# Casting the next batch's inputs on GpSimd in place of ScalarE, adding the residual's bias earlier, and taking one head group's running sums ahead of a hidden-layer remainder on VectorE

## The chip, the cores and the metric

One core of one Trainium2 chip runs the whole kernel. The metric is the device time of one execution in microseconds (us). The engines have their own instruction streams and meet only at semaphores: TensorE (PE in the profile; PEld is its loading of weights), VectorE (DVE), ScalarE (ACT), GpSimd (POOL) and SyncE (SP), which here issues nearly all transfers.

## The reference, cut to what matters

A transformer layer with cross-attention over B = 16 batches, S = 256 rows, D = 512 features, H = 16 heads of 32, hidden width F = 2048, in fp32. Queries and keys share one weight. The scores are softmaxed twice: the first softmax gives a distance effect by a cumulative sum, which scales the scores for the second.

```python
q, k, v = proj(query, Wk, bk), proj(key, Wk, bk), proj(values, Wv, bv)
scores = einsum('bhqd,bhkd->bhqk', q, k) / sqrt(dk)
s1 = softmax(where(allow, scores, NEG)) * allow
dist_scores = sqrt(clip((sum(s1) - cumsum(s1)) * |i - j|, 0))
total_effect = clip(exp(dist_scores * -softplus(gammas)), 1e-5, 1e5)
attn = softmax(where(allow, scores * total_effect, NEG))
x = layer_norm(query + (attn @ v) @ Wo.T + bo, ln1_w, ln1_b)
x = layer_norm(x + relu(x @ W1.T + b1) @ W2.T + b2, ln2_w, ln2_b)
```

## The kernel before, in words

TensorE multiplies fp32 numbers in three passes (lines 227 to 229): every operand is held as a high part (a copy in the type fp32r, which rounds) and a low part (the number less its high part), and high times high, high times low and low times high are summed. So each operand costs a copy for the high part and a subtraction on VectorE for the low part. The activations of batch i are `x_raw` and `c_raw` (128 partitions x 1024 elements each), their high parts `x_hi` and `c_hi`, their low parts `x_lo` and `c_lo` (line 1270).

The work is a software pipeline written out by hand: after a beginning that covers batches 0 and 1 (`first`), a step runs for i = 2 to 15, and in it lie the attention of batch i, the rest of batch i-1's attention with its output projection and layer norm, and the hidden layer of batches i-2 and, at the step's end, i-1. Each engine's order inside a step is fixed by its own `step` function. A step has four parts, one for each group of four heads (c = 0 to 3). `now`, `last`, `ffn` and `done` say which batches exist, and `ahead` is true when batch i+1 exists, so for i = 2 to 14. `AHEAD` (batches 2 to 5) are the batches whose values were multiplied in the beginning; for the others TensorE makes them with `values(i, 0)` at the end of the step before and `values(i, 1)` inside the step.

What the change touches lies in the last part of a step (c = 3), with one exception:

- SyncE issues `x_raw` and `c_raw` of batch i+1 (lines 258 and 261), and later the rows of batch i into `u_sb` for the residual (line 413).
- ScalarE casts them: `x_high(i + 1)` (line 972) and `c_high(i + 1)` (line 976), between two copies of transposed attention (`turned`, line 920) and ahead of `first_exp(i, 3)` (line 890).
- VectorE finishes the masks and maxima of the scores (`mask_scores`, line 1310), makes the low parts of the inputs (line 1270), adds the hidden layer's result to its rows (`add_rows`, line 1423), makes the low part of the first pair of hidden units of batch i-1 (`hidden_low(i-1, 0)`, line 1417), and then takes the running sums of head group 3 (`running_sums(i, 3)`, lines 1322 to 1334).
- TensorE, in its order at the end of the step: `hidden(i-1, 0)`, `attend(i, 1)`, `queries_keys(i+1, 0)`, `hidden(i-1, 1)`, for batches outside AHEAD `values(i+1, 0)`, and `add_hidden(i-1, 0)`, which waits for the low part that `hidden_low(i-1, 0)` makes. ScalarE's `relu(i-1, 1)` waits for it too, since it overwrites its source.
- GpSimd has one instruction in a step, in the second part: `add_bias(i-1)` (line 1727), which adds the output bias to `u_sb` and waits for the maxima of head group 1 of batch i.

Of the kernel before, what the change touches and what calls it, by code (L numbers as in the profile page):

```python
# [20 lines left out]
def build(nc, x_rows, x_t, ctx_t, wk, bk, wv, bv, wo, bo, gammas, ln1_w, ln1_b,  # L21
          w1, b1, w2, b2, ln2_w, ln2_b, out):
    B, S, D = x_rows.shape
# [5 lines left out]
    NQ = D // P  # L29
# [33 lines left out]
    with ExitStack() as whole:  # L63
        def sem(name):
            return whole.enter_context(nc.semaphore(name))

        def tensor(name, shape, dt=F32, stack=whole):
            return stack.enter_context(nc.sbuf_tensor(name, shape, dt))
# [5 lines left out]
        with ExitStack() as loaded:  # L74
            wk_raw, wv_raw, wo_raw = (tensor(n, [P, KT, D], F32, loaded) for n in ("wk_raw", "wv_raw", "wo_raw"))
            x_raw, c_raw = (tensor(n, [P, KT, S], F32, loaded) for n in ("x_raw", "c_raw"))
# [25 lines left out]
        x_hi, c_hi = (tensor(n, [P, KT, S], F32R) for n in ("x_hi", "c_hi"))  # L102
# [43 lines left out]
        xraw_in = sem("xraw_in")  # L146
        craw_in = sem("craw_in")
        xrow_in = sem("xrow_in")
        xc_hi_ok = sem("xc_hi_ok")
# [14 lines left out]
        nm1_ok = sem("nm1_ok")  # L164
# [10 lines left out]
        nm2_ok = sem("nm2_ok")  # L175
# [678 lines left out]
        def _(act):  # L854
# [112 lines left out]
                    nc.scalar.activation(xt_hi[:, k], of[:, S * (k % 2):S * (k % 2) + S], ACT.Identity,  # L967
                                         bias=nb2_col[:, k:k + 1]).then_inc(xt_hi_ok, 1)

            def x_high(i):  # L970
                act.wait_ge(xraw_in, 16 * i + 16)
                nc.scalar.copy(x_hi[:], x_raw[:]).then_inc(xc_hi_ok, 1)

            def c_high(i):
                act.wait_ge(craw_in, 16 * i + 16)
                nc.scalar.copy(c_hi[:], c_raw[:]).then_inc(xc_hi_ok, 1)

            def relu(i, p):
                g = NP * i + p
                act.wait_ge(h_mm, g + 1)  # L980
                if p > 0 or i > 0:
                    act.wait_ge(h_lo_ok, g)
                else:
                    act.wait_ge(col_ok, 1)
                for r in range(2):
                    e = nc.scalar.activation(h_sb[:, r], h_bank[:, S * r:S * r + S], ACT.Relu,  # L986
                                             bias=b1_col[:, 2 * p + r:2 * p + r + 1])
                e.then_inc(h_ok, 1)
# [9 lines left out]
            def features(i, p):  # L998
                relu(i, p)
                hidden_high(i, p)  # L1000
# [98 lines left out]
            def step(i, now, last, ffn, done, ahead):  # L1099

                if last:
                    turned(i - 1, 2, 0)
                    effect(i - 1, 3)
                if ffn:
                    features(i - 2, 2)
                if last:
                    turned(i - 1, 2, 1)
                    turned(i - 1, 2, 2)
                if now:
                    first_exp(i, 0)  # L1110
                if now:
                    qk_copy(i, 1)
                if last:
                    reciprocals(i - 1, 2)
                    second_exp(i - 1, 3, 0)
                if ffn:
                    features(i - 2, 3)
                if last:
                    second_exp(i - 1, 3, 1)
                if done:  # L1120
                    deviation2(i - 3)
                if now and i not in AHEAD:
                    value_rows(i, 1)
                if last:
                    concat_high(i - 1, 2)


                if last:
                    turned(i - 1, 3, 0)
                if now:  # L1130
                    effect(i, 0)
                if ffn:
                    features(i - 2, 4)
                if last:
                    turned(i - 1, 3, 1)
                    turned(i - 1, 3, 2)
                if now:
                    first_exp(i, 1)
                    qk_copy(i, 2)
                if last:  # L1140
                    reciprocals(i - 1, 3)
                    concat_high(i - 1, 3)
                if now:
                    second_exp(i, 0, 0)
                if ffn:
                    features(i - 2, 5)
                if now:
                    second_exp(i, 0, 1)


                if now:
                    turned(i, 0, 0)
                    effect(i, 1)
                if ffn:
                    features(i - 2, 6)
                if now:
                    turned(i, 0, 1)
                if last:
                    deviation1(i - 1)
                if now:  # L1160
                    turned(i, 0, 2)
                    first_exp(i, 2)
                    qk_copy(i, 3)
                    second_exp(i, 1, 0)
                if ffn:
                    features(i - 2, 7)
                if now:
                    reciprocals(i, 0)
                    second_exp(i, 1, 1)
                if last:  # L1170
                    rows_high(i - 1, 0)


                if now:
                    turned(i, 1, 0)
                    concat_high(i, 0)
                    effect(i, 2)
                if last:
                    rows_high(i - 1, 1)
                if now:  # L1180
                    turned(i, 1, 1)
                if ahead:
                    x_high(i + 1)
                if now:
                    turned(i, 1, 2)
                if ahead:
                    c_high(i + 1)
                    first_exp(i, 3)
                if last:
                    features(i - 1, 0)  # L1190
                if now and not ahead:
                    first_exp(i, 3)
                    features(i - 1, 1)
                if now:
                    reciprocals(i, 1)
                    second_exp(i, 2, 0)
                if ahead:
                    qk_copy(i + 1, 0)
                if now:
                    second_exp(i, 2, 1)  # L1200
                if last and (ahead or not now):
                    features(i - 1, 1)
                if now:
                    concat_high(i, 1)
                if ahead and i + 1 not in AHEAD:
                    value_rows(i + 1, 0)
# [50 lines left out]
        def _(dve):  # L1257
# [162 lines left out]
            def add_rows(i):  # L1420
                dve.wait_ge(y_step, NP * i + NP)
                for t in range(RT):
                    nc.vector.tensor_tensor(rows[:, i % 2, t], y_bank[t][:], rows[:, i % 2, t], ALU.add).then_inc(y_ok, 1)
# [101 lines left out]
            def step(i, now, last, ffn, done, ahead):  # L1525
# [86 lines left out]
                    inputs_low(i + 1)  # L1612
                if ffn and i <= B:
                    add_rows(i - 2)
                if last:
                    hidden_low(i - 1, 0)
                if now:
                    running_sums(i, 3)
                if now and not ahead:
                    hidden_low(i - 1, 1)  # L1620
                if now:
                    concat(i, 1)
# [51 lines left out]
        def _(pool):  # L1674
# [7 lines left out]
            def inputs_high(i):  # L1682
                pool.wait_ge(xraw_in, 16 * i + 16)
                nc.gpsimd.tensor_copy(x_hi[:], x_raw[:]).then_inc(xc_hi_ok, 1)
                pool.wait_ge(craw_in, 16 * i + 16)
                nc.gpsimd.tensor_copy(c_hi[:], c_raw[:]).then_inc(xc_hi_ok, 1)
# [38 lines left out]
            def add_bias(i):  # L1725
                pool.wait_ge(xrow_in, 16 * i + 16)
                nc.gpsimd.tensor_tensor(u_sb[:], u_sb[:], bo_bc[:].unsqueeze(1).broadcast_to([P, RT, D]),
                                        ALU.add).then_inc(xb_ok, 1)

            def first():  # L1730
                for at in range(4):
                    split_high(at)
                for n in range(2 * NQ):
                    if n == 2:
                        inputs_high(1)
                    for at in split_in(n):
                        if 1 <= at and at + 3 < FT:
                            split_high(at + 3)
                    if n == 4:
                        pool.wait_ge(s_mm, NS * (NQ + 1))  # L1740
                        pool.wait_ge(cons_in, 16 * 6)
                        pool.wait_ge(const_ok, CONSTS + 1)
                        nc.gpsimd.tensor_tensor(l1b_bc[:], l1b_bc[:], b2_bc, ALU.add).then_inc(col_ok, 1)
                        add_bias(0)
                    if n == 6:
                        inputs_high(2)

            def step(i, now, last, ffn, done, ahead):
                if now:

                    pool.wait_ge(nm1_ok, NQ * i + 2)
                    add_bias(i - 1)

            def final():
                pool.wait_ge(nm2_ok, NQ * B)
                add_bias(B - 1)

            over_batches(first, step, final)


# [41 lines left out]
```

## Time and profile before

| what | value |
|---|---|
| time, three runs | 1514.71, 1515.37 (median), 1516.79 us |
| the profiled execution's own time | 1516.79 us |
| its span, first to last instruction | 1515.0 us |
| TensorE busy | 1458.3 us, 96% of the span |
| VectorE busy | 1135.2 us, 75% |
| ScalarE busy | 1044.6 us, 69% |
| GpSimd busy | 80.9 us, 5% |
| mean granted TensorE clock | 0.988 of full speed |
| bytes moved | 337.27 MB, 223 GB/s |
| chain that ended last | 86% TensorE, 8% VectorE, 2% DMA |

The busy shares are means over the whole span. In the page's forty slices TensorE stands at 9 tenths or more from the sixth slice to the last but one, and at 5 to 8 tenths in the first five. VectorE and ScalarE have pauses in every step. GpSimd is busy in the beginning only, but for one addition in each step.

### The profile page before, as it was taken

The numbers are of one execution on the slowest core, as the hardware profiler recorded it, in microseconds if no ns is written. First come the engines' busy times: TensorE is split into PE (matmuls) and PEld (weight loads), VectorE is DVE, ScalarE is ACT, GpSimd is POOL, SyncE is SP. The second block draws the span as 40 slices with busy tenths as digits, with TensorE's granted clock in tenths as the row PEclk, the third lists the DMA queues.
The fourth block names the chain that finished last, engine by engine and source line by source line (L and its number), as shares of the span: only waits on it lengthen the run. The fifth ranks groups of instructions, "written<-read, shape, count | busy, mean of one in ns | idle before, by whom it ended". The sixth has DMA issues, their size and how long they took to land.

```text
span 1515.0 us, 34684 instructions
## 1 busy us (share of the span) xinstructions
PE 1458.3 (96%) x13024; PEld 1221.1 (81%) x13024; DVE 1135.2 (75%) x3972; ACT 1044.6 (69%) x2690; POOL 80.9 (5%) x75
## 2 busy tenths in 40 slices
PE   5788799999999999999999999999999999999997
PEld 4456688888888888888888888888888888888886
DVE  6997778887887768687777877768787776868533
ACT  4765668687786767777676867768777677776622
POOL 4113000000000000000000000000000000000000
PEclk9899999999999999999999999999999999999999
DMA  7675656666566555655565555556565655564876
GB/s 279 248 251 197 223 195 254 234 223 237 198 258 226 211 206 213 209 200 209 212 232 207 211 207 209 206 203 233 207 224 190 225 215 203 215 209 171 331 278 250
DMA packets 64998, 337.27 MB, mean 223 GB/s; under 512 B 8384, under 2 KB 9408, under 8 KB 32192
## 3 DMA queue, kind: packets, MB, share of 16 engines
q1 hardware_dynamic: 64256, 335.06, 61.4%
q8 instruction: 104, 1.70, 0.4%
q14 instruction: 62, 0.51, 0.1%
q10 hardware_dynamic: 576, 0.00, 0.0%
HBM read 307.77 MB, written 27.26 MB: 221 GB/s over the span
## 4 chain that ended last, share of the span: by engine, by line
PE 86%; DVE 8%; DMA 2%; ACT 1%; issue 1%; POOL 0%; SPq 0%; POOLq 0%; ACTq 0%; DVEq 0%
PE bank L227 23%; PE bank L229 22%; PE bank L228 22%; PE bank L487 9%; PE bank L501 6%; PE bank L526 2%; DVE w_sb L1334 2%; DVE w_sb L1322 1%; PE bank L543 1%; DVE w_ring L1302 1%; PE bank L516 1%; DMA w_ring<-w_split 1%; PE bank L529 1%; DVE w_sb L1344 1%; DVE s_sb L1310 1%
## 5 line engine op out<-in xcount | busy, mean ns | idle before, releaser
L227 PE MATMUL bank<-xt_hi,w_ring 128*128 128x256 f32 x1024 | 298.5, 292 | 4.0 <-DMA w_ring<-w_split 2.2
L229 PE MATMUL bank<-xt_hi,w_ring 128*128 128x256 f32 x1024 | 290.2, 283 | 0.0
L228 PE MATMUL bank<-xt_lo,w_ring 128*128 128x256 f32 x1024 | 290.1, 283 | 0.0
L1310 DVE CUSTOM_DVE_ANT_0 s_sb<-bank,mask 128x256 f32<-128x256 f32 (+7 forms) x512 | 130.8, 304 | 150.6 <-PE bank L487 149.4
L920 ACT COPY pt_sb<-bank 128x512 f32<-128x512 f32 x192 | 111.5, 581 | 167.2 <-PE bank L501 167.2
L910 ACT ACTIVATE p_sb<-w_sb,nm 128x32 f32<-128x32 f32 (+7 forms) x512 | 205.7, 405 | 4.0 <-DVE nm L1349 3.9
L890 ACT ACTIVATE w_sb<-s_sb,nm 128x161 f32<-128x161 f32 (+7 forms) x512 | 164.2, 404 | 62.7 <-DVE nm L1318 62.7
L227 PE MATMUL bank<-w_ring,h_hi 128*128 128x512 f32 x512 | 206.7, 404 | 0.7 <-DMA w_ring<-w_split 0.7
L227 PEld LDWEIGHTS bank<-xt_hi,w_ring 128*128 128x128 f32 x1024 | 196.4, 192 | 11.7 <-issue 11.2
L229 PE MATMUL bank<-w_ring,h_lo 128*128 128x512 f32 x512 | 200.3, 391 | 0.0
L228 PE MATMUL bank<-w_ring,h_hi 128*128 128x512 f32 x512 | 200.1, 391 | 0.0
L228 PEld LDWEIGHTS bank<-xt_lo,w_ring 128*128 128x128 f32 x1024 | 196.8, 192 | 0.3
L229 PEld LDWEIGHTS bank<-xt_hi,w_ring 128*128 128x128 f32 x1024 | 196.5, 192 | 0.0
L487 PE MATMUL bank<-qk_sb 32*32 32x256 f32 (+7 forms) x4096 | 165.0, 288 | 26.3 <-DVE m L1310 24.7
L487 PEld LDWEIGHTS bank<-qk_sb 32*32 32x32 f32 x4096 | 102.2, 105 | 95.7 <-issue 41.6
L1322 DVE TENSOR_TENSOR_SCAN w_sb<-carry,w_sb 128x1160 f32<-128x1160 f32 x64 | 165.4, 2584 | 15.6 <-ACT w_sb L890 15.6
L986 ACT ACTIVATE h_sb<-bank,b_col 128x256 f32<-128x256 f32 x256 | 106.0, 465 | 74.3 <-PE bank L229 74.2
L1334 DVE SCALAR_TENSOR_TENSOR w_sb<-w_sb,gz,dist 128x160 f32<-128x160 f32 (+7 forms) x512 | 154.3, 375 | 2.3
L1344 DVE CUSTOM_DVE_ANT_0 w_sb<-w_sb,s_sb 128x160 f32<-128x160 f32 (+7 forms) x512 | 126.4, 314 | 2.2
L1417 DVE TENSOR_TENSOR h_lo<-h_sb,h_hi 128x512 fp32r<-128x512 f32 x128 | 87.7, 685 | 52.8 <-ACT h_hi L996 52.8
L501 PE MATMUL bank<-ident,p_sb 128*128 128x128 f32 x768 | 118.9, 277 | 1.8 <-ACT pt_sb L920 1.8
L227 PEld LDWEIGHTS bank<-w_ring,h_hi 128*128 128x128 f32 x512 | 96.2, 188 | 27.1 <-issue 8.1
(136 smaller groups left out, 2928.9 us busy)
## 6 DMA issues: line engine op xcount, KB each, us to landing
w_ring<-w_split SPq DMA_DIRECT2D x252, 1024.0 KB, 4.9
w_split<-w_ring SPq DMA_DIRECT2D x32, 512.0 KB, 5.1
x_raw<-x_t SPq DMA_DIRECT2D x16, 512.0 KB, 3.8
c_raw<-ctx_t SPq DMA_DIRECT2D x16, 512.0 KB, 4.9
u_sb<-x_rows SPq DMA_DIRECT2D x16, 512.0 KB, 6.0
ring_raw<-w SPq DMA_DIRECT2D x32, 256.0 KB, 5.1
out<-rows SPq DMA_DIRECT2D x15, 512.0 KB, 7.1
ahead_c<-ctx_t SPq DMA_DIRECT2D x4, 512.0 KB, 8.9
```

What stands on the lines that cost most here:

```text
L227: nc.tensor.matmul(dst, a_hi, b_hi, start=start, stop=False)
L228: nc.tensor.matmul(dst, a_hi, b_lo, start=False, stop=False)
L229: return nc.tensor.matmul(dst, a_lo, b_hi, start=False, stop=stop)
L487: mm = nc.tensor.matmul(s_bank[n % 2][on, at:at + WIDTH[b]], qk_sb[on, c % 2, 0, R * b:R * b + R], qk_sb[on, c % 2, 1, S - WIDTH[b]:S], st ...
L501: mm = nc.tensor.transpose(pt_bank[:, P * m:P * m + P], p_sb[:, at:at + P], ident[:])
L890: e = nc.scalar.activation(w_sb[:, c % 2, at], s_sb[:, c % 2, at], ACT.Exp, scale=SCALE, bias=nm1[:, c, b:b + 1])
L910: e = nc.scalar.activation(p_sb[:, at:at + WIDTH[b]], w_sb[:, c % 2, W_AT[b]:W_AT[b] + WIDTH[b]], ACT.Exp, scale=SCALE, bias=nm2[:, c, b:b ...
L920: nc.scalar.copy(pt_sb[:, n], pt_bank[:]).then_inc(pt_ok, 1)
L1310: m = nc.vector.tensor_tensor_reduce(out=s_sb[:, c % 2, W_AT[b] + 1:W_AT[b] + 1 + WIDTH[b]], in0=s_bank[n % 2][:, at:at + WIDTH[b]], in1=m ...
L1322: nc.vector.tensor_tensor_scan(w_sb[:, c % 2], carry[:], w_sb[:, c % 2], 0.0, ALU.mult, ALU.add).then_inc(scan_ok, 1)
L1334: r = nc.vector.scalar_tensor_tensor(w, w, gz[:, c, SLOT[b]:SLOT[b] + 1], dist[:, 0:WIDTH[b]], ALU.mult, ALU.mult)
L1344: r = nc.vector.tensor_tensor_reduce(out=w, in0=w, in1=s_sb[:, c % 2, W_AT[b] + 1:W_AT[b] + 1 + WIDTH[b]], scale=1.0, scalar=NEG, op0=ALU. ...
```

## The change

Three edits, and the line numbers of the changed kernel are 6 to 12 lower than those of the kernel before:

- the casts of batch i+1's inputs leave ScalarE, and GpSimd makes them (`inputs_high`, which the beginning uses already), as soon as each transfer has landed;
- `add_bias(i)` follows the landing of batch i's rows at once and no longer waits for the maxima of the next step;
- on VectorE, for i = 2 to 14, `running_sums(i, 3)` comes ahead of `hidden_low(i-1, 0)`.

```diff
@@ ScalarE, step
                 if now:
                     turned(i, 1, 1)
-                if ahead:
-                    x_high(i + 1)
-                if now:
                     turned(i, 1, 2)
-                if ahead:
-                    c_high(i + 1)
+                if now and ahead:
                     first_exp(i, 3)
@@ VectorE, step
                 if ffn and i <= B:
                     add_rows(i - 2)
+                if now and ahead:
+                    running_sums(i, 3)
                 if last:
                     hidden_low(i - 1, 0)
-                if now:
+                if now and not ahead:
                     running_sums(i, 3)
-                if now and not ahead:
                     hidden_low(i - 1, 1)
@@ GpSimd, first
                     if n == 6:
                         inputs_high(2)
+                    if n == 7:
+                        add_bias(1)
@@ GpSimd, step and final
             def step(i, now, last, ffn, done, ahead):
-                if now:
-
-                    pool.wait_ge(nm1_ok, NQ * i + 2)
-                    add_bias(i - 1)
+                if ahead:
+                    inputs_high(i + 1)
+                if last and now:
+                    add_bias(i)
 
             def final():
-                pool.wait_ge(nm2_ok, NQ * B)
-                add_bias(B - 1)
+                pass
```

VectorE's order at the end of the first step (i = 2), before the change; the 128x1160 operation is the cumulative sum, and `h_lo` is what `hidden_low(i-1, 0)` makes:

```order
L1270 TENSOR_TENSOR c_lo<-c_raw,c_hi 128x1024 [waits xc_hi_ok]
L1423 TENSOR_TENSOR rows<-bank,rows 128x512 [waits y_step]
L1423 TENSOR_TENSOR rows<-bank,rows 128x512
L1417 TENSOR_TENSOR h_lo<-h_sb,h_hi 128x512 [waits h_hi_ok]
L1322 SCALAR_TENSOR_TENSOR w_sb<-carry,w_sb 128x1160 [waits e1_ok]
L1327 RECIPROCAL zi<-w_sb 128x4 [waits scan_ok]
L1328 RECIPROCAL zi<-w_sb 128x4
L1330 TENSOR_SCALAR gz<-zi,gamma 128x8 [waits zi_ok]
L1334 SCALAR_TENSOR_TENSOR w_sb<-w_sb,gz,dist 128x160 [waits gz_ok]
```

The same place after the change, to the end of the running sums:

```order
L1258 TENSOR_TENSOR c_lo<-c_raw,c_hi 128x1024 [waits xc_hi_ok]
L1411 TENSOR_TENSOR rows<-bank,rows 128x512 [waits y_step]
L1411 TENSOR_TENSOR rows<-bank,rows 128x512
L1310 SCALAR_TENSOR_TENSOR w_sb<-carry,w_sb 128x1160 [waits e1_ok]
...
L1322 SCALAR_TENSOR_TENSOR w_sb<-w_sb,gz,dist 128x256
L1322 SCALAR_TENSOR_TENSOR w_sb<-w_sb,gz,dist 128x32
L1405 TENSOR_TENSOR h_lo<-h_sb,h_hi 128x512 [waits h_hi_ok]
L1357 TENSOR_TENSOR cc_sb<-bank,cc_sb 128x256 [waits zi_row_ok]
```

The twelve instructions of the running sums (the cumulative sum, two reciprocals, a product and eight products with the distances) now stand ahead of `h_lo`.

GpSimd's last instructions before the change:

```order
L1686 CAST c_hi<-c_raw 128x1024 [waits craw_in]
L1727 TENSOR_TENSOR u_sb<-u_sb,bo_bc 128x1024 [waits xrow_in,nm1_ok] x14
L1727 TENSOR_TENSOR u_sb<-u_sb,bo_bc 128x1024 [waits xrow_in,nm2_ok]
```

and, after the change, from the end of the beginning into the first step:

```order
L1673 CAST x_hi<-x_raw 128x1024 [waits xraw_in]
L1675 CAST c_hi<-c_raw 128x1024 [waits craw_in]
L1716 TENSOR_TENSOR u_sb<-u_sb,bo_bc 128x1024 [waits xrow_in]
L1673 CAST x_hi<-x_raw 128x1024 [waits xraw_in]
```

Each of the thirteen steps with `ahead` has two casts and one addition on GpSimd, and each starts with the landing of its transfer.

## Rows read from the trace of the kernel before

**Rows 1.** Busy us of each engine, with counts, over steps 2 to 14.
```profile
205.00:1358.00 1153.00, 1153.00 (x10536) 975.67 (x10535) 887.12 (x3198) 842.58 (x2178) 31.15 (x13) 1.00 0.60 215
```
**Rows 2.** TensorE in order of time: start, us, what; step 12, then step 3.
```profile
1133.89 0.39 PE L227 MATMUL bank<-x_hi,wk_hi 128*128 128x256 f32 x1
...
1142.50 0.39 PE L227 MATMUL bank<-w_ring,h_hi 128*128 128x512 f32 x1
...
340.89 0.40 PE L227 MATMUL bank<-w_ring,h_hi 128*128 128x512 f32 x1
```
**Rows 3.** ScalarE in order of time, step 12.
```profile
1122.97 0.51 ACT L933 ACTIVATE cc_hi<-cc_sb,bv_col 128x256 fp32r<-128x256 f32 x1
...
1130.59 1.05 ACT L976 CAST c_hi<-c_raw 128x1024 fp32r<-128x1024 f32 x1
1132.38 2.57 ACT L890 ACTIVATE w_sb<-s_sb,nm 128x161 f32<-128x161 f32 x8 [0.74 <-DVE nm L1318]
```
**Rows 4.** VectorE in order of time, step 12; in brackets its idle time before.
```profile
1119.17 2.32 DVE L1334 SCALAR_TENSOR_TENSOR w_sb<-w_sb,gz,dist 128x160 f32<-128x160 f32 x8
...
1127.80 0.88 DVE L1411 SCALAR_TENSOR_TENSOR xt_lo<-bank,nb_col,xt_hi 128x256 fp32r<-128x256 f32 x2 [1.06 <-ACT xt_hi L967]
...
1132.25 1.22 DVE L1270 TENSOR_TENSOR x_lo<-x_raw,x_hi 128x1024 fp32r<-128x1024 f32 x1
...
1134.52 1.28 DVE L1423 TENSOR_TENSOR rows<-bank,rows 128x512 f32<-128x512 f32 x2
1136.35 0.69 DVE L1417 TENSOR_TENSOR h_lo<-h_sb,h_hi 128x512 fp32r<-128x512 f32 x1 [0.54 <-ACT h_hi L996]
1136.96 2.57 DVE L1322 TENSOR_TENSOR_SCAN w_sb<-carry,w_sb 128x1160 f32<-128x1160 f32 x1
...
1142.35 0.42 DVE L1369 TENSOR_TENSOR cc_sb<-bank,cc_sb 128x256 f32<-128x256 f32 x1
```
**Rows 5.** VectorE in order of time, step 3.
```profile
335.72 1.28 DVE L1423 TENSOR_TENSOR rows<-bank,rows 128x512 f32<-128x512 f32 x2
```
**Rows 6.** SyncE's issues in order of time, step 12.
```profile
1115.43 0.33 SPq L258 DMA_DIRECT2D x_raw<-x_t  x1
1115.81 0.64 SPq L261 DMA_DIRECT2D c_raw<-ctx_t  x1
...
1130.32 0.38 SPq L413 DMA_DIRECT2D u_sb<-x_rows  x1
```
**Rows 7.** The same transfers: KB each, us from issue to landing.
```profile
x_raw<-x_t SPq DMA_DIRECT2D x1, 512.0 KB, 3.5
c_raw<-ctx_t SPq DMA_DIRECT2D x1, 512.0 KB, 5.2
...
u_sb<-x_rows SPq DMA_DIRECT2D x1, 512.0 KB, 6.2
```
**Rows 8.** GpSimd and VectorE in order of time, three places of the beginning, and step 12.
```profile
29.04 1.04 POOL L1720 CAST w_ring<-ring_raw 128x1024 fp32r<-128x1024 f32 x1 [9.59 <-DMA ring_raw<-w]
29.63 0.36 DVE L1310 CUSTOM_DVE_ANT_0 s_sb<-bank,mask 128x192 f32<-128x192 f32 x1 [0.43 <-PE bank L487]
...
90.35 1.04 POOL L1720 CAST w_ring<-ring_raw 128x1024 fp32r<-128x1024 f32 x1 [9.89 <-DMA ring_raw<-w]
90.40 1.20 DVE L1344 CUSTOM_DVE_ANT_0 w_sb<-w_sb,s_sb 128x192 f32<-128x192 f32 x1
...
116.84 2.46 POOL L1727 TENSOR_TENSOR u_sb<-u_sb,bo_bc 128x1024 f32<-128x1024 f32 x1
116.98 2.47 DVE L1334 SCALAR_TENSOR_TENSOR w_sb<-w_sb,gz,dist 128x128 f32<-128x128 f32 x1
...
1088.39 2.40 POOL L1727 TENSOR_TENSOR u_sb<-u_sb,bo_bc 128x1024 f32<-128x1024 f32 x1 [87.59 <-DVE nm L1318]
```
**Rows 9.** VectorE's instructions by shape: count, busy us and mean ns.
```profile
L1344 DVE CUSTOM_DVE_ANT_0 w_sb<-w_sb,s_sb 128x192 f32<-128x192 f32 x64 | 23.6, 369 | 0.0
...
L1334 DVE SCALAR_TENSOR_TENSOR w_sb<-w_sb,gz,dist 128x128 f32<-128x128 f32 x64 | 24.4, 382 | 0.0
```

More of the change, by code:

```diff
@@ L968, in rows_high @@
                                          bias=nb2_col[:, k:k + 1]).then_inc(xt_hi_ok, 1)
[L970 to L976, printed above, removed]
             def relu(i, p):
```

## The prediction

> **What bounds the kernel now.** I read the busy time by stretches first. From 205 to 1358 us, which is steps 2 to 14, TensorE is busy for 1153.00 of 1153.00 us at a granted clock of 1.00 [rows 1]. The reader is to see three things in that row: no pause in TensorE, VectorE at 887 us and ScalarE at 843 us, so both with pauses, and GpSimd at 31 us, almost empty. In this stretch an edit can therefore gain nothing by making another engine quicker. It can only lose, where it makes an operand late for TensorE. So I looked next, in the order of time, at the end of one step on each engine, and noted for each operand that the change moves when it is ready and when TensorE takes it. Last I looked for places where GpSimd and VectorE work at once, since the change puts 4.5 us of GpSimd work into each step's busiest part.
>
> **The order on VectorE, taken alone.** In step 12, `add_rows` ends at 1134.52 + 1.28 = 1135.80 [rows 4]. Now `hidden_low(i-1, 0)` follows at 1136.35 (it idles 0.54 us for ScalarE) and ends at about 1136.96, where the running sums start. These take until 1142.35, so 5.39 us. In the new order the sums start at 1135.80. Their source is ready: `first_exp` ends at 1132.38 + 2.57 = 1134.95 [rows 3]. They end at 1141.19, and `hidden_low` adds 0.61 us (1136.96 - 1136.35): its result is there at 1141.80 in place of 1136.96. TensorE takes it at 1142.50, in `add_hidden(i-1, 0)` [rows 2]. So 0.70 us are left in hand, and nothing is lost, in the ten steps i = 5 to 14.
>
> In steps 2 to 4 batch i+1 is in AHEAD, TensorE has no `values(i+1, 0)` to do, and comes to `add_hidden` sooner. Step 3: `add_rows` ends at 335.72 + 1.28 = 337.00 [rows 5], plus 5.39 and 0.61 is 343.00, and TensorE is there at 340.89 [rows 2]. It waits 2.1 us, and nothing lies behind in its queue that could go first. Three steps: 6.3 us. This edit alone makes 1516.8 + 6.3.
>
> **The casts on GpSimd.** Off ScalarE go two casts of about 1.05 us. They buy nothing there: after the second, ScalarE idles 0.74 us until VectorE has the maxima for `first_exp` [rows 3], and that wait stays. On GpSimd a cast of 128x1024 takes 1.04 us when nothing is in its way [rows 8], so its own time is no matter. What it does to VectorE is. Rows 8 show three meetings. During the cast at 29.04, VectorE's mask addition, which reads PSUM and one SBUF tensor, takes 0.36 us for 192 columns, no more than the product of the same width has in the mean (0.369 [rows 9]). During the cast at 90.35, VectorE's product of two SBUF tensors, same width, takes 1.20 us against that same mean, and it ends some 0.2 us after the cast does: it stood still for the length of the cast, 0.83 us more. So an operation of VectorE with two SBUF inputs that comes up while GpSimd works waits for GpSimd's whole instruction.
>
> The Trainium skill states this in "GPSIMD Engine Reference", section Specifications: GpSimd's SBUF interfaces are shared with VectorE, and contend with VectorE instructions that have two SBUF inputs or run in a 2-port mode. The trace agrees: the product of two SBUF tensors stood still for 0.83 us, and the mask addition with its one SBUF input did not. By the rule as by the rows, the casts and the addition can cost time though TensorE and ScalarE get no new work, and the sum below stands or falls with it.
>
> When do the casts come? The issues stand at 1115.43 and 1115.81, and landing takes 3.5 and 5.2 us, so 1118.9 and 1121.0 [rows 6, 7]. VectorE's eight products with the distances, two SBUF inputs each, run from 1119.17 to 1121.49 [rows 4], and the first meeting stretches them to 1122.3. Both casts fall inside. Two times 0.83 is 1.65 us: the products end at about 1123.1. What is next on VectorE is the product of `concat(i, 0)`, at about 1123.4 to its end, and ScalarE, which now starts the cast of it at 1122.97 [rows 3], starts 0.5 us late, with the whole decay effect and the high part of the turned rows behind it. For that high part VectorE idles 1.06 us before 1127.80 [rows 4]; this idle swallows VectorE's own lateness but not ScalarE's 0.5 us. From there to `add_rows` VectorE has no pause, so all of it is 0.5 us late. On the way `x_lo` ends at 1132.25 + 1.22 + 0.5 = 1133.97 against TensorE's 1133.89 [rows 2, 4], a stall of 0.1 us that is no sum of its own, since the larger one behind it takes it in. Bounds for the casts: 0, if the pauses swallow all, and 2.1 us, two whole casts with nothing swallowed. I take 0.5.
>
> **The bias addition on GpSimd.** It takes 2.40 us, and before it ran at 1088.39, released by VectorE's maxima, far from the running sums [rows 8]. Now it starts when the rows land: 1130.32 + 6.2 = 1136.5 [rows 6, 7]. The cumulative sum, two SBUF inputs, then runs since 1136.3 (1135.80 + 0.5) and ends at 1138.9. GpSimd waits for that and takes its turn ahead of VectorE's products. Rows 8 have this meeting: the addition at 116.84, 2.46 us, and the product at 116.98, which takes 2.47 us against a mean of 0.382 [rows 9], 2.1 us more. Between the cumulative sum and the first product lie 0.5 us of short operations that may go on meanwhile, or may not. If the rows land just ahead of the sum, it is the sum that waits, and for 2.4. Bounds 0 (the addition slips into a pause) and 2.4; I take 2.0, near to the row.
>
> **The sum.** The low part is ready at 1141.80 + 0.5 + 2.0 = 1144.3, TensorE wants it at 1142.50: 1.8 us in each of ten steps, 18 us. In steps 2 to 4 it is 2.1 + 0.5 + 2.0 = 4.6, three times, 13.8 us. TensorE has no pause in which to win this back, and the next step's work hangs on it, so the stalls add. The beginning and the end get one bias addition each at a new place, which may hold VectorE for 0 to 2 us, where TensorE has pauses of its own; I put 1 us for both. Together 32.8 us. Against the profiled execution's own 1516.8 us (span 1515.0 and 1.8 around it) that is 1549.6; the median of the three runs is 1.4 lower, so I predict 1548.
>
> **Rivals.**
> First, GpSimd works beside VectorE at no cost, and only the order counts: 1516.8 + 6.3 - 1.4, so 1522. For it: GpSimd is busy for 31 of 1153 us in the stretch [rows 1], and a cast takes as long on it as on ScalarE. Against it: the two stretched products in rows 8. The Trainium skill's "GPSIMD Engine Reference", section Engine selection, has one-input operations there at about line rate, and by that alone this would be the case.
>
> Second, the lateness runs on into the next step: ScalarE's `relu(i-1, 1)` waits for the same low part, then come its cast of `concat(i, 1)`, VectorE's totals and the next masks, all behind it. If TensorE then waits another microsecond for these, thirteen more: 1561. For it: VectorE is busy for 887 of 1153 us and has little to catch up with. Against it: `add_hidden` itself gives TensorE twelve matmuls of 512 columns after the stall, in which the others can draw level.
>
> Third, on the other side: ScalarE sets the pace, and TensorE's full row hides waits behind modelled ends. Then 2.1 us fewer on ScalarE in thirteen steps gives 27 us, 1488. It decides from the point where TensorE waits more than the forecast's 1.8 us a step on ScalarE without the profile showing it. Against it: ScalarE idles ahead of `first_exp`, in the very place where the casts go [rows 3].
>
> Fourth, the new order doesn't do what it says: the running sums are held up by something else in steps 2 to 4 no less than before, the meetings fall into pauses, and the time stays at 1515. For it speaks only that VectorE has 266 us of pauses in the stretch [rows 1].
>
> **How the numbers follow.** Forecast 0.66, with its own range of 1538 to 1559: with the casts free it is 1.3 us in ten steps and 4.1 in three, 25.3 us with nothing at the ends, 1541, and 3 less if the addition holds VectorE for 1.8; with the casts at 1.0 and the addition at 2.4 it is 2.7 and 5.5, 43.5 us and 1559. First rival 0.12, second 0.11, third 0.05, fourth 0.06. To leave out no more than two in ten, the range reaches to the first rival and to the second: 1521 to 1562. About 0.2% either way is what a measurement of this kernel can tell from no change, 3 us. Faster has the third rival, 0.05; the same has the fourth and a little of the first, 0.07; slower has the rest, 0.88.
>
> **What would show it.** In the trace of the changed kernel: TensorE waits thirteen times for the VectorE instruction that writes `h_lo`, about 1.8 us in ten of them and 4.6 in three, and the later steps last about 91.8 us in place of 90.0 (87.59 + 2.40 between two bias additions [rows 8]). GpSimd's additions stand inside or right behind the cumulative sum, and one product of the eight has some 2 us in place of 0.4; the products at 1119 have one or two instructions of 1.2 us. If those products keep their length, the step on the meetings is wrong and only steps 2 to 4 wait. If TensorE has no such wait at all, the bound was misread.

## The result, and the profile of the changed kernel

The changed kernel takes 1555.4 us (median of four runs, 1555.12 to 1556.75) against 1515.95 us for the kernel before (1514.71 to 1516.79): 39.4 us more, a ratio of 1.0263 with a 95% interval of 1.0245 to 1.0281. The forecast was 1548 us in a range of 1521 to 1562. The profiled execution took 1558.47 us and its span is 1556.7 us, 41.7 us more than the span before.

The page of the changed kernel: each engine's busy time, share and instructions, then the chain of work that ended last, by engine and by line.

```profile
PE 1470.5 (94%) x13024; PEld 1226.4 (79%) x13024; DVE 1179.4 (76%) x3972; ACT 1021.6 (66%) x2664; POOL 122.8 (8%) x101
...
PE 60%; DVE 30%; ACT 5%; DMA 2%; issue 2%; POOL 0%; SPq 0%; POOLq 0%; ACTq 0%; DVEq 0%
PE bank L227 17%; PE bank L229 15%; PE bank L228 15%; PE bank L487 7%; DVE w_sb L1322 7%; DVE w_sb L1310 6%; PE bank L501 4%; DVE w_sb L1332 2%; DVE s_sb L1298 2%; DVE gz L1318 1%; DVE rows L1392 1%; PE bank L526 1%; ACT w_sb L899 1%; ACT w_sb L897 1%; DVE c_lo L1258 1%
```

ScalarE's busy time fell by 23 us and GpSimd's rose by 42 us. The chain tells the rest: before it was 86% TensorE and 8% VectorE, now VectorE holds 30%, with the products with the distances (line 1322 of the changed kernel) and the cumulative sum (line 1310) as its first lines.

What TensorE waited for (in all, times, longest), first over the whole run, then in order of time at two of the waits: step 2, and step 12, whose place before is in [rows 2].

```profile
PE bank L227 <- DVE h_lo L1405: 27.9, 14, 4.4
...
260.18 0.80 PE L227 MATMUL bank<-w_ring,h_hi 128*128 128x512 f32 x1 [4.42 <-DVE h_lo L1405]
...
1177.27 0.50 PE L227 MATMUL bank<-w_ring,h_hi 128*128 128x512 f32 x1 [1.18 <-DVE h_lo L1405]
```

In the kernel before there was no such wait. Now there are fourteen, one in each of steps 2 to 15. Those of steps 2, 3 and 4 last 4.42, 3.96 and 4.43 us, those of steps 5 to 14 1.2 to 1.6 us, and the last, in step 15, 1.7 us.

VectorE and GpSimd of the changed kernel in order of time in step 12, beside [rows 4, 8]:

```profile
1152.41 1.04 POOL L1673 CAST x_hi<-x_raw 128x1024 fp32r<-128x1024 f32 x1 [69.75 <-DMA x_raw<-x_t]
1152.50 3.85 DVE L1322 SCALAR_TENSOR_TENSOR w_sb<-w_sb,gz,dist 128x160 f32<-128x160 f32 x8
1154.08 1.04 POOL L1675 CAST c_hi<-c_raw 128x1024 fp32r<-128x1024 f32 x1 [0.63 <-DMA c_raw<-ctx_t]
...
1169.46 2.57 DVE L1310 TENSOR_TENSOR_SCAN w_sb<-carry,w_sb 128x1160 f32<-128x1160 f32 x1
1169.57 4.66 POOL L1716 TENSOR_TENSOR u_sb<-u_sb,bo_bc 128x1024 f32<-128x1024 f32 x1 [14.44 <-DMA u_sb<-x_rows]
1172.06 0.18 DVE L1315 RECIPROCAL zi<-w_sb 128x4 f32<-128x4 f32 x1
1172.16 0.15 DVE L1316 RECIPROCAL zi<-w_sb 128x4 f32<-128x4 f32 x1
1172.35 1.91 DVE L1318 TENSOR_SCALAR gz<-zi,gamma 128x8 f32<-128x8 f32 x1
1174.29 2.32 DVE L1322 SCALAR_TENSOR_TENSOR w_sb<-w_sb,gz,dist 128x160 f32<-128x160 f32 x8
1176.53 0.68 DVE L1405 TENSOR_TENSOR h_lo<-h_sb,h_hi 128x512 fp32r<-128x512 f32 x1
```

The reader is to see two meetings. The eight products with the distances last 3.85 us in place of 2.32: both casts fall into them. The bias addition is released 0.1 us after the cumulative sum has begun; it waits the sum out (4.66 us in place of 2.40), and then it is VectorE that waits, in the small product `gz` (1.91 us, where 0.23 us is usual). `h_lo` is written at 1177.2 and TensorE goes on at 1177.27. In four of the ten steps 5 to 14 (6, 7, 10 and 14) the rows land just ahead of the sum instead, and then the sum waits, 2.0 to 2.1 us.

The lateness that each step adds I worked out from the starts of the second turn of rows (line 543, which each step has once) in each trace, less those of the kernel before. It is the table that the rest goes by. The profiled executions differ by 1 to 3 us in the beginning, in either direction, so only increments from step to step are used.

| kernel | steps 2, 3, 4: us added | each of steps 5 to 14 | step 15 to the last turn |
|---|---|---|---|
| the change | 7.2, 7.1, 7.6 | 1.6 to 2.1, 17.7 in all | 1.7 |
| order alone | 3.8, 3.8, 2.3 | 0.0 | 0.0 |
| order and casts | 4.3, 4.3, 4.4 | 0.1 to 0.2 | 0.0 |
| order and bias addition | 6.7, 5.5, 6.6 | 1.2, once 1.5 | 1.7 |
| GpSimd's part alone | 0.5, 1.2, 0.3 | 0.0 to 0.2 | 3.1 |

The rows for step 2, in the kernel before and then in the changed one, show how a step's loss is made up: the second turn of rows, and the first matmul of `add_hidden`.

```profile
241.52 0.66 PE L543 MATMUL bank<-ident,rows 128*128 128x128 f32 x4
256.44 0.40 PE L227 MATMUL bank<-w_ring,h_hi 128*128 128x512 f32 x1
...
240.49 0.66 PE L543 MATMUL bank<-ident,rows 128*128 128x128 f32 x4
```

Before, `add_hidden` starts 14.92 us after the turn. After the change it starts at 260.18, 19.69 us after it, so 4.77 us later. (The idle time of 4.42 us in the row above is less, since it counts from the modelled end of the matmul before and leaves out what TensorE was already late by.) Steps 3 and 4 give 4.33 and 4.64 us in the same way, steps 5 to 14 1.4 to 1.9 us. What a step loses beyond that comes behind the wait: the twelve matmuls of `add_hidden`, to the start of the next operation, take 2.8 us before, 2.95 us in steps 5 to 14 after the change, and 5.2 to 5.4 us in steps 2 to 4.

### The profile page after: what moved, and what is told of

Same layout as the page of the kernel before. It is cut to its first block, busy times and chain, and to the rows that moved or that the text cites. A ratio compares the mean times of both kernels' runs of the same rounds, so it can differ in the third digit from the quotient of the medians.

```text
span 1556.7 us, 34669 instructions
## 1 busy us (share of the span) xinstructions
PE 1470.5 (94%) x13024; PEld 1226.4 (79%) x13024; DVE 1179.4 (76%) x3972; ACT 1021.6 (66%) x2664; POOL 122.8 (8%) x101
## 4 chain that ended last, share of the span: by engine, by line
PE 60%; DVE 30%; ACT 5%; DMA 2%; issue 2%; POOL 0%; SPq 0%; POOLq 0%; ACTq 0%; DVEq 0%
PE bank L227 17%; PE bank L229 15%; PE bank L228 15%; PE bank L487 7%; DVE w_sb L1322 7%; DVE w_sb L1310 6%; PE bank L501 4%; DVE w_sb L1332 2%; DVE s_sb L1298 2%; DVE gz L1318 1%; DVE rows L1392 1%; PE bank L526 1%; ACT w_sb L899 1%; ACT w_sb L897 1%; DVE c_lo L1258 1%
## 5 line engine op out<-in xcount | busy, mean ns | idle before, releaser
L227 PE MATMUL bank<-w_ring,h_hi 128*128 128x512 f32 x512 | 211.3, 413 | 28.5 <-DVE h_lo L1405 27.9
L228 PE MATMUL bank<-w_ring,h_hi 128*128 128x512 f32 x512 | 203.0, 397 | 0.0
L1310 DVE TENSOR_TENSOR_SCAN w_sb<-carry,w_sb 128x1160 f32<-128x1160 f32 x64 | 178.6, 2790 | 13.1 <-ACT w_sb L890 13.1
L1322 DVE SCALAR_TENSOR_TENSOR w_sb<-w_sb,gz,dist 128x160 f32<-128x160 f32 (+7 forms) x512 | 173.1, 410 | 2.3
```

The source lines that it names most:

```text
L227: nc.tensor.matmul(dst, a_hi, b_hi, start=start, stop=False)
L228: nc.tensor.matmul(dst, a_hi, b_lo, start=False, stop=False)
L1310: nc.vector.tensor_tensor_scan(w_sb[:, c % 2], carry[:], w_sb[:, c % 2], 0.0, ALU.mult, ALU.add).then_inc(scan_ok, 1)
L1322: r = nc.vector.scalar_tensor_tensor(w, w, gz[:, c, SLOT[b]:SLOT[b] + 1], dist[:, 0:WIDTH[b]], ALU.mult, ALU.mult)
```

## The experiments

**Which part costs what.** Four kernels, each with some of the edits. Their differences are the hunks of the change, so the diffs are short.

The order alone:

```diff
@@ VectorE, step, on the kernel before
+                if now and ahead:
+                    running_sums(i, 3)
                 if last:
                     hidden_low(i - 1, 0)
-                if now:
+                if now and not ahead:
                     running_sums(i, 3)
-                if now and not ahead:
                     hidden_low(i - 1, 1)
```

> The new order on VectorE alone (running sums of head group 3 ahead of hidden_low in the steps with a next batch); casts and bias addition as before. My account: TensorE waits for h_lo in steps 2 to 4 only, 2.1 us each, 6.3 us in all, so 1522 us, and the ten later steps keep 90.0 us; if a wait of 2.1 us already brings the granted clock down to a half for the twelve matmuls behind it, as the waits of 4.4 us did (2.4 us more each), 1529 us. Rival (the order by itself is the cause in all thirteen steps): waits of over 1 us in the ten later steps too, 1540 us or more. Rival (the order is harmless, only GpSimd's work counts): 1516 us.

Measured: 1525.9 us, ratio 1.0063 (1.0049 to 1.0077). The waits, and the granted clock behind two of the three (columns: stretch, its length, busy us with counts of PE, PEld, DVE, ACT and POOL, the clock, the share and GB/s of DMA):

```profile
PE bank L227 <- DVE h_lo L1417: 6.1, 3, 2.0
...
346.00:348.00 2.00, 0.13 (x1) 0.13 (x2) 2.00 (x7) 0.47 (x3) 0.00 (x0) 1.00 0.64 147
348.00:350.00 2.00, 2.00 (x8) 1.65 (x9) 0.30 (x2) 1.78 (x4) 0.00 (x0) 0.85 0.99 422
350.00:352.00 2.00, 2.00 (x5) 1.08 (x4) 1.90 (x6) 0.00 (x0) 0.00 (x0) 0.50 0.00 0
352.00:354.00 2.00, 2.00 (x32) 1.49 (x32) 0.85 (x7) 0.13 (x1) 0.00 (x0) 0.79 0.38 82
...
436.00:438.00 2.00, 1.85 (x8) 1.54 (x9) 0.43 (x2) 1.78 (x4) 0.00 (x0) 1.00 0.92 389
438.00:440.00 2.00, 2.00 (x31) 1.30 (x30) 1.77 (x6) 0.09 (x1) 0.00 (x0) 1.00 0.12 49
```

Three waits of 2.02 us, as worked out, and none in the ten later steps: the place and the size of the wait were right. But the time rose by 9.4 us and not by 6.3. After the waits of steps 2 and 3 the clock goes from 1.00 (2.4 GHz) to 0.50 (1.2 GHz) for some 3 us; after that of step 4, which is as long, it stays up. Those steps lose 3.8, 3.8 and 2.3 us. Neither of my two cases (1522 and 1529) holds: it lies between, since the fall comes after two of three equal waits.

GpSimd's part alone (the GpSimd and ScalarE hunks of the change, VectorE's order as before):

> GpSimd's part alone: casts on GpSimd and the bias addition at the landing of the rows, with VectorE's order as before. My account: h_lo is made before the running sums and is in time by over 4 us, the meetings of GpSimd and VectorE delay only what has slack; 1515 to 1519 us, no wait for h_lo in the trace, while the cumulative sum or a product is still seen 2 us longer than in the kernel before. Rival (contention for the memory ports costs by itself, whatever the order): 1530 to 1535 us.

Measured: 1522.2 us, ratio 1.0039 (1.0026 to 1.0051), some 3 us above my upper end. In steps 5 to 14 the lateness is 0.2 us in most; the trace shows TensorE waiting for the masks in some of them:

```profile
PE bank L227 <- DVE h_lo L1405: 2.4, 2, 2.2
...
1128.91 0.86 PE L487 MATMUL bank<-qk_sb 32*32 32x192 f32 x24 [0.16 <-DVE m L1298]
...
1410.31 2.40 POOL L1715 TENSOR_TENSOR u_sb<-u_sb,bo_bc 128x1024 f32<-128x1024 f32 x1 [88.13 <-DMA u_sb<-x_rows]
1410.32 4.82 DVE L1310 TENSOR_TENSOR_SCAN w_sb<-carry,w_sb 128x1160 f32<-128x1160 f32 x1 [1.77 <-ACT w_sb L890]
...
1418.70 0.50 PE L227 MATMUL bank<-w_ring,h_hi 128*128 128x512 f32 x1 [2.25 <-DVE h_lo L1405]
...
1420.00:1422.00 2.00, 2.00 (x6) 1.54 (x5) 1.90 (x7) 1.97 (x4) 0.00 (x0) 0.50 0.05 21
```

The bias addition of batch 15 gets the turn 0.01 us ahead of the cumulative sum, holds it for 2.25 us (4.82 in place of 2.57), and TensorE waits 2.25 us for the second pair's `h_lo`, which stands behind the sums in step 15 in every version. The clock falls again. So of the 5.7 us some 3.1 are at step 15; the prediction had put 0 to 2 us for both ends together. The rival at 1530 to 1535 falls: without the new order GpSimd's work costs little in the ten later steps. And nothing is gained by the 26 casts that ScalarE is rid of.

New order and casts (bias addition where it was):

> New order and casts on GpSimd, the bias addition in its old place. My account: the casts make h_lo 0.5 us late, of which 0.7 us in hand swallow all in the ten later steps; steps 2 to 4 wait 2.6 us each: 1523 to 1525 us, or 1530 if such a wait halves the clock. Rival (the casts are the dearer part, both held VectorE up to 2.1 us): 1.4 us more in each of ten steps and in three, 1541 us.

Measured: 1531.8 us, ratio 1.0100 (1.0084 to 1.0115). Three waits for `h_lo` of 2.3 us (6.9 in all) and a fall of the clock behind all three, so 4.3, 4.3 and 4.4 us; in the later steps no wait for `h_lo` at all, but 0.1 to 0.2 us at the masks. Counted from the second turn of rows, `h_lo` is written at 17.5 to 17.6 us where it was 17.05 with the order alone, so the casts make it 0.5 us later, and the 0.7 us in hand take that. The time is 2 us above what was expected for the case in which the clock falls (1530).

New order and bias addition (casts on ScalarE):

> New order and the bias addition at the landing of the rows, the casts on ScalarE as before. My account: h_lo 2.0 us later than with the order alone, so 1.3 us of wait in ten steps (13 us), 4.1 us in steps 2 to 4 with the clock at a half behind each (4.1 + 2.4, three times, 19.5 us), and 2 to 3 us at the end: 1549 to 1551 us. Rival (casts dearer): 1525 to 1530 us.

Measured: 1549.1 us, ratio 1.0212 (1.0198 to 1.0226). The waits of steps 5 to 14 are 0.92 us (once 1.26) and cost 1.2 us each (once 1.5), where I had 1.3; those of steps 2 to 4 are 3.7 us. The bias addition is by far the dearer of GpSimd's two jobs, and the rival falls. With the casts on top a step costs 1.77 in the mean: the casts add 0.5 to 0.6 us.

**Steps 2 to 4 against the others.**

```diff
@@ VectorE, step, on the changed kernel
-                if now and ahead:
+                if now and ahead and i + 1 not in AHEAD:
                     running_sums(i, 3)
                 if last:
                     hidden_low(i - 1, 0)
+                if now and (not ahead or i + 1 in AHEAD):
+                    running_sums(i, 3)
                 if now and not ahead:
-                    running_sums(i, 3)
                     hidden_low(i - 1, 1)
```

> The change as it is, but in steps 2 to 4, where the next batch is in AHEAD, VectorE keeps the old order. My account: the 7.2, 7.1 and 7.6 us that these steps lost fall to what the GpSimd edits alone cost there (0.6, 1.2 and 0.3 us): 19.8 us back, 1535.5 us, and the ten later steps still lose 1.6 to 2.1 us each. Rival (the loss of those steps comes from GpSimd and not from the order): under 5 us back, 1550 us or more.

Measured: 1538.7 us, ratio 1.0155 (1.0138 to 1.0172): 3 us above the 1535.5 expected and 16.6 us below the changed kernel's median. In the trace it is 0.3, 0.6 and 0.3 us for the three steps in place of 7.2, 7.1 and 7.6, which is 20.6 us back. The two figures differ because the profiled execution of the changed kernel took 3.1 us more than its median and this one 0.5 us less; where those microseconds lie in the other executions is not shown. The ten later steps keep their 1.5 to 2.1 us. The rival falls.

**What the clock adds.** In the changed kernel and in the one with the order alone, TensorE gets matmuls to do in the wait of steps 2 to 4 (18, or 8):

```diff
@@ TensorE, step
+                if ahead and i + 1 in AHEAD:
+                    pe.wait_ge(y_ok, RT * (i - 1))
+                    for m in range(18):
+                        nc.tensor.matmul(y_bank[0][:], wk_hi[:, m % KT, 0:P], wv_hi[:, m % KT], start=True, stop=True)
                 if last:
                     add_hidden(i - 1, 0)
```

> The change as it is, and in steps 2 to 4 TensorE does 18 matmuls of 512 columns, whose result nothing uses, ahead of its wait for h_lo (some 4.2 us of work in the wait of 4.4 us). If the idle time brings the granted clock down, the clock stays at 1.00 and the twelve matmuls of add_hidden take 2.8 us in place of 5.2: 2.4 us less in each of three steps, 1548 us, though TensorE has more work. Rival (the half clock has another cause): 1555 us or a little more, with the clock at 0.50 as before.

Measured: 1551.7 us, ratio 1.0240 (1.0225 to 1.0255). The granted clock of the changed kernel behind its wait in step 2, and then, from the kernel with the matmuls, the same place:

```profile
256.00:258.00 2.00, 0.00 (x0) 0.00 (x0) 1.89 (x7) 0.56 (x3) 0.00 (x0) 1.00 0.59 123
258.00:260.00 2.00, 0.00 (x0) 0.00 (x0) 2.00 (x7) 0.00 (x0) 0.00 (x0) 0.58 0.95 401
260.00:262.00 2.00, 1.82 (x4) 1.49 (x5) 0.46 (x2) 1.75 (x4) 0.00 (x0) 0.50 0.00 0
262.00:264.00 2.00, 2.00 (x6) 1.56 (x5) 1.75 (x6) 0.11 (x1) 0.00 (x0) 0.50 0.00 0
264.00:266.00 2.00, 2.00 (x20) 1.16 (x23) 0.48 (x1) 0.00 (x0) 0.00 (x0) 0.72 0.00 0
```

```profile
254.65 4.26 PE L815 MATMUL bank<-wv_hi,wk_hi 128*128 128x512 f32 x18
259.26 0.50 PE L227 MATMUL bank<-w_ring,h_hi 128*128 128x512 f32 x1 [0.35 <-DVE h_lo L1409]
...
260.00:262.00 2.00, 2.00 (x10) 1.52 (x9) 0.73 (x3) 1.17 (x3) 0.00 (x0) 1.00 0.00 0
262.00:264.00 2.00, 2.00 (x35) 1.55 (x34) 1.93 (x7) 0.29 (x1) 0.00 (x0) 1.00 0.25 41
```

With idle time ahead the clock falls, here while TensorE still waits, and the twelve matmuls of `add_hidden` take from 260.18 to 265.4, 5.2 us; with work ahead it stays at 1.00 and they take 3.0 us, 259.26 to 262.23. The steps lose 4.9, 4.5 and 4.8 us in place of 7.2, 7.1 and 7.6: 7.7 us back in the trace where 7.2 were expected. The medians of the two differ by 3.7 us only, and 1551.7 is that much above the 1548 expected: as above, the profiled execution of the changed kernel was 3.1 us above its median, and this one was 1.1 us below. The intervals of the two ratios overlap, so it is the traces that show the gain. That TensorE idled is the cause of the fall: in all three steps it goes away with the idling, and on the other engines nothing was changed. What the steps still lose, 4.9, 4.5 and 4.8 us, is the later start of `add_hidden` (4.77, 4.33 and 4.64) and little else.

> The new order alone (casts and bias addition as in the kernel before), and in steps 2 to 4 eight matmuls of 512 columns, whose result nothing uses, in TensorE's wait of 2.0 us. If idle time brings the clock down, these steps lose 2.1 us in place of 3.9: 5 us less than the order alone, 1520.5 us. Rival (another cause): 1526 us.

Measured: 1521.9 us, ratio 1.0043 (1.0028 to 1.0058), the three steps lose 2.25 us each in place of 3.8, 3.8 and 2.3. The wait alone costs 2.3 us and the clock up to 1.6 us on top.

**How long VectorE stands still.** GpSimd adds the bias to half of the rows only:

```diff
@@ GpSimd, add_bias, on the changed kernel
-                nc.gpsimd.tensor_tensor(u_sb[:], u_sb[:], bo_bc[:].unsqueeze(1).broadcast_to([P, RT, D]),
-                                        ALU.add).then_inc(xb_ok, 1)
+                nc.gpsimd.tensor_tensor(u_sb[:, 0], u_sb[:, 0], bo_bc[:], ALU.add).then_inc(xb_ok, 1)
```

> The change as it is, but GpSimd adds the output bias to the first half of the rows only (the second half goes without it), so its instruction takes 1.2 us in place of 2.4. If VectorE stands still for as long as GpSimd's instruction lasts, h_lo comes 1.2 us sooner: ten steps lose 0.4 to 0.9 us in place of 1.6 to 2.1, and steps 2 to 4 1.2 us less each or somewhat more: 1538 to 1541 us. Rival (a meeting has a fixed price, or the two share the ports word by word): 1550 us or more.

Measured: 1538.0 us, ratio 1.0152 (1.0137 to 1.0167), the lower end of what was expected. One step of it, a step in which the rows land ahead of the sum:

```profile
1154.17 1.29 POOL L1716 TENSOR_TENSOR u_sb<-u_sb,bo_bc 128x512 f32<-128x512 f32 x1 [13.64 <-DMA u_sb<-x_rows]
1154.28 3.62 DVE L1310 TENSOR_TENSOR_SCAN w_sb<-carry,w_sb 128x1160 f32<-128x1160 f32 x1
```

and, from step 14 of the changed kernel, the same meeting with the whole addition:

```profile
1352.44 2.41 POOL L1716 TENSOR_TENSOR u_sb<-u_sb,bo_bc 128x1024 f32<-128x1024 f32 x1 [14.04 <-DMA u_sb<-x_rows]
1352.75 4.53 DVE L1310 TENSOR_TENSOR_SCAN w_sb<-carry,w_sb 128x1160 f32<-128x1160 f32 x1
```

The sum, 2.57 us by itself, takes 1.05 us more behind 1.29 us of GpSimd's and 1.96 us more behind 2.41 us of it. VectorE comes 0.11 and 0.31 us after GpSimd, so 1.18 and 2.10 us of GpSimd's instruction are left: in both VectorE loses what is left of it, less 0.13 and 0.14 us. A fixed price would not give this, nor would a sharing word by word, in which GpSimd's addition would be longer too (2.41 us here, 2.40 in [rows 8]). In six of the ten later steps the half addition is released during the sum, and then it is `gz` that waits, 0.80 us in place of the 1.91 of the whole addition. The ten later steps lose 0.5 to 1.0 us each, 1.1 us less in the mean than with the whole addition.

**A version faster than both?** In steps 2 to 14 TensorE has no pause before the change, so none of the three edits can gain there. What is left is the beginning, where the clock falls after long waits in the kernel before, too. I filled two of them on the kernel before (28 matmuls into `av_bank` ahead of `scores(0, 2, 2)`, 24 into `y_bank[1]` ahead of `scores(1, 3, 2)`, like those above).

> The kernel before, with none of the three edits, and in the beginning two of TensorE's long waits for VectorE (7.2 us until 48.7 us and 6.3 us until 159.2 us) filled with 28 and 24 matmuls of 512 columns whose result nothing uses. If idle time brings the clock down, the clock stays at 1.00 after both; behind the second wait the eight triples of matmuls no longer take 0.64 us but 0.36, so up to 2 us are gained there and under 1 us at the first: 1513 us, a version faster than both. Rival: VectorE and not TensorE sets the pace in the beginning, the clock stays up and the time is the same, 1515 to 1516 us.

Measured: 1515.5 against 1516.5 us, ratio 0.9995 (0.9986 to 1.0003): no difference that can be told, and the 1513 expected was not reached. The clock of the stretch from 160 to 165 us did rise from 0.55 to 1.00, and the profiled execution was 2.3 us shorter (span 1512.7), but executions scatter by as much in the beginning. The runs don't decide whether there is a gain of a microsecond.

## Why the prediction was right, and where it was not

The direction, the two meetings of GpSimd with VectorE and the ten later steps held; the term for steps 2 to 4 was too small, since it left out the clock. The measured time lies inside the forecast's own range of 1538 to 1559, but not for the reason that made that range so wide: its upper end stood for casts at 1.0 and an addition at 2.4 us, and neither came. Point by point:

- **The bound.** TensorE without a pause in steps 2 to 14 [rows 1]: every later microsecond of an operand beyond what was in hand came through in full, and the lighter ScalarE gave nothing back in any of the kernels.
- **The order alone.** 0.70 us in hand in ten steps, 2.1 us of wait in three: measured 0.66 us in hand, 0.0 of loss, and waits of 2.02 us. The loss of these steps was 3.8, 3.8 and 2.3 us.
- **The casts.** Products with the distances 1.65 us longer: measured 3.85 - 2.32 = 1.53. `h_lo` 0.5 us later: 0.5 without the bias addition, 0.3 to 0.5 with it. The longer products also push `mask_scores(i, 3, 0)`, and where `h_lo` is in time this costs 0.1 to 0.2 us a step; in the changed kernel the wait for `h_lo` behind it takes it in.
- **The bias addition.** 2.0 us, from the one meeting in [rows 8]: measured 1.7 (the wait in `gz`) in the six steps where it came during the sum, and 2.0 to 2.1 in the four where it came ahead of it. That explains the two sizes of the loss, 1.6 to 1.7 and 1.9 to 2.1 us a step. That GpSimd waits for the sum and then has its turn was right; the instruction that it holds is `gz`, one of the short operations that the prediction left open, and not one of the eight products.
- **Ten later steps.** 18 us predicted, 17.7 measured. It is the predicted lateness at `add_hidden`, 16.4 us in all where 18 were forecast, and 0.13 us a step for twelve matmuls that take 2.95 us behind a wait and 2.82 without one.
- **Steps 2 to 4, the step that failed.** Predicted 4.6 us each, 13.8 in all; measured 21.9. The lateness was right: `add_hidden` starts 4.77, 4.33 and 4.64 us later, 13.7 in all. The other 8.1 us come behind it at half the clock: the twelve matmuls take 5.2 to 5.4 in place of 2.8 us, and in steps 3 and 4 the work behind them is slow for another 0.5 and 0.8 us. The prediction took a stall of TensorE to cost its length. In the kernel before, the clock in this stretch was 1.00 [rows 1] and nothing there warned of it. But the page's mean is 0.988, and what is missing lies nearly all in the beginning, where long waits are followed by half the clock (a wait of 6.3 us until 159.2, and 0.55 from 160 to 165 us), and I did not ask why. The view of busy time and clock by stretches, laid over those waits, would have shown that the term was missing.
- **The two ends.** 1 us predicted. Step 15 costs 1.7 us by itself. From the last turn of rows to the end the profiled execution lost another 1.5 us: there the clock was at 0.50 from 1511.0 to 1514.4, behind a wait of 1.86 us for a transfer of weights, and in the kernel before it stayed up behind one of 1.88 us. The beginning scatters too much to say.
- **The second rival**, lateness running into the next step, did not come: the loss of a step is its own lateness and what the matmuls behind it take. The first (GpSimd free of cost, 1522 us) falls with the 29.5 us that lie between the order alone and the whole change, the third and the fourth with the changed kernel itself.

## What to carry to other kernels

An engine at 5% is not free room: before work goes to GpSimd, list what VectorE does at the moment when its transfers land, and price each meeting at up to the length of GpSimd's whole instruction. Where TensorE runs without a pause, the gap between an operand's readiness and its use is the whole budget of an edit (here 0.7 us), and a loop's steps can differ in it: the three steps with less work for TensorE at their end paid first. And a stall of TensorE costs more than its length where it brings the clock down (here two of three waits of 2.0 us, and all of 2.25 us and more from step 2 to step 15), so a longer wait and the matmuls behind it are to be priced together.

## What was not expected of the hardware

After waits of 1.2 to 1.7 us the granted clock stayed at 1.00; after three waits of 2.0 us it fell to 0.50 twice and stayed once; after the longer ones of steps 2 to 4 (2.3 to 4.4 us, with casts, bias addition or both) and the one of 2.25 us in step 15 it fell to 0.50 every time, and matmuls put into the wait took the fall away. The length of a wait does not decide it alone: near the end, behind waits for weights, it stayed up after six of 1.77 to 1.90 us in other kernels and fell after the one of 1.86 us in the changed one; and at 87 us it stayed up after 2.38 us in the kernel before and fell after 2.37 us in the changed one. A small product of VectorE with one SBUF tensor of 128x8 and a column as its factor (`gz`) also waits for GpSimd, 1.91 us in place of 0.23, while the two reciprocals just ahead of it keep their 0.18 and 0.15 us, though GpSimd's addition was under way then as well (it ends at 1174.23 and takes 2.40 us by itself, so it ran from 1171.83 at the latest). So it is not only operations with two SBUF tensors that meet GpSimd. The Trainium skill's "GPSIMD Engine Reference", section Specifications, names instructions in a 2-port mode as the second kind that contends; the trace agrees if this product is one, which no run here shows.
